# The front half of one attention batch moved into the last memory step, with the memory drain kept whole ahead of the first scores

**Profile.** One profiled execution on the slowest core, in us unless ns is written; L12 is line 12 of the kernel. 1 busy time (PEld: TensorE's weight loads), 2 busy tenths in 40 slices (PEclk: granted clock), 3 DMA queues, 4 the chain that ended last, 5 costly groups with the idle time before them and its releaser, 6 DMA issues.

```text
span 1783.4 us, 31317 instructions
## 1 busy us (share of the span) xinstructions
PE 1590.7 (89%) x10417; PEld 1215.6 (68%) x10417; DVE 993.2 (56%) x3337; ACT 694.9 (39%) x1678; POOL 552.9 (31%) x782
## 2 busy tenths in 40 slices
PE   4898999998739999959999999999997698898999
PEld 3566665665425767648889899899886455555887
DVE  6888888988841000136534444344353478878464
ACT  2555555564412121213334343343342355654422
POOL 3665555554640111022011010120100356553100
PEclk8999999999859999969999999999998799989999
DMA  7433432222123232330000000000000333220000
GB/s 164 121 100 102 122 101 60 76 58 75 64 78 112 76 135 89 132 127 1 1 1 1 2 1 1 2 1 1 1 1 0 82 106 88 56 60 2 12 19 18
DMA packets 140191, 100.26 MB, mean 56 GB/s; under 512 B 21878, under 2 KB 133555, under 8 KB 139776
## 3 DMA queue, kind: packets, MB, share of 16 engines
q1 hardware_dynamic: 131888, 89.54, 17.9%
q0 software_dynamic: 3072, 7.45, 1.1%
q10 hardware_dynamic: 5072, 1.26, 0.5%
HBM read 42.11 MB, written 18.91 MB: 34 GB/s over the span
## 4 chain that ended last, share of the span: by engine, by line
PE 55%; issue 6%; DVE 6%; POOL 5%; ACT 2%; DMA 1%; DVEq 0%; SPq 0%; POOLq 0%; ACTq 0%
PE bank L1542 6%; PE bank L1554 6%; PE bank L1885 5%; PE bank L614 3%; PE bank L604 3%; PE bank L1948 3%; PE bank L1980 3%; POOL psums L904 3%; PE bank L1923 2%; PE bank L1901 2%; PE bank L1978 2%; PE bank L1969 2%; PE bank L1921 2%; PE bank L1990 1%; PE bank L1910 1%
## 5 line engine op out<-in xcount | busy, mean ns | idle before, releaser
L904 POOL TENSOR_TENSOR psums<-arena 128x256 f32<-128x256 f32 x384 | 283.9, 745 | 277.9 <-ACT arena L1380 274.9
L1380 ACT ACTIVATE arena<-bank 128x512 f32<-128x512 f32 (+1 forms) x384 | 212.6, 561 | 277.7 <-PE bank L1107 249.5
L1837 POOL TENSOR_TENSOR arena<-arena,ones 128x256 f32<-128x256 f32 x64 | 46.4, 725 | 457.4 <-ACT arena L2070 457.3
L1088 PE MATMUL bank<-arena 96*128 96x256 bf16 (+1 forms) x768 | 146.7, 275 | 35.6 <-DMA arena<-k_part 15.2
L1107 PE MATMUL bank<-arena 98*128 98x256 bf16 (+1 forms) x768 | 143.7, 269 | 1.5 <-DMA arena<-shift_rows 0.8
L1088 PEld LDWEIGHTS bank<-arena 96*128 96x128 bf16 x768 | 57.7, 100 | 110.5 <-issue 32.8
L1885 PE MATMUL bank<-ctxs,arena 128*128 128x256 f32 (+1 forms) x512 | 120.6, 360 | 0.0
L1542 PE MATMUL bank<-oT,arena 128*128 128x512 f32 x256 | 113.8, 603 | 1.0 <-ACT oT L1566 1.0
L1554 PE MATMUL bank<-arena 128*128 128x256 f32 x512 | 112.6, 380 | 0.7 <-ACT arena L1573 0.7
L711 DVE CUSTOM_DVE_ANT_0 masked<-bank,kmask 128x256 bf16<-128x256 f32 x256 | 96.6, 418 | 28.3 <-PE bank L1088 26.6
L1695 DVE TENSOR_TENSOR arena<-bank,C 128x192 f32<-128x192 f32 x128 | 45.5, 355 | 115.9 <-PE bank L1911 113.2
(11 more groups left out here) (337 smaller groups left out, 3536.3 us busy)
## 6 DMA issues: line engine op xcount, KB each, us to landing
arena<-k_part SPq DMA_DIRECT2D x288, 64.0 KB, 2.4
arena<-q_part SPq DMA_DIRECT2D x282, 64.0 KB, 2.4
arena<-in_L_ffn_w SPq DMA_DIRECT2D x16, 1024.0 KB, 7.8
xe_rows<-arena SPq DMA_DIRECT2D x16, 257.0 KB, 3.9
arena<-xe_rows SPq DMA_DIRECT2D x16, 257.0 KB, 8.8
out_rows<-arena SPq DMA_DIRECT2D x16, 256.0 KB, 3.8
ctxs<-in_ctx SPq DMA_DIRECT2D x16, 256.0 KB, 3.0
arena<-in_L_attn_w_kv SPq DMA_DIRECT2D x2, 1024.0 KB, 4.9
```

Source lines behind the costliest of these rows:

```text
L904: nc.gpsimd.tensor_tensor(psums[:, i % 8, :], probsT[:, i % 8, 0, :], probsT[:, i % 8, 1, :], ALU.add).then_inc(s_ps, 1)
L1088: last = nc.tensor.matmul(bank[i % 2][:, j * cols:(j + 1) * cols], qS[0:STACK, g % 2, head_of(i), j * P:(j + 1) * P], kS[0:STACK, g % 2, h ...
L1380: nc.scalar.activation(to, frm, ACT.Exp).then_inc(s_ex, 1)
```

**Timings so far.**

| what | value |
|---|---|
| time, median of 3 | 1782.9 us |
| the profiled execution's own time | 1785.1 us, span 1783.4 us |
| TensorE matmul (PE) | busy 1590.7 us, 89% of the span |
| VectorE (DVE) | busy 993.2 us, 56% |
| ScalarE (ACT) | busy 694.9 us, 39% |
| GpSimd (POOL) | busy 552.9 us, 31% |
| mean granted clock of TensorE | 0.954 |
| share of PE in the chain that ended last | 55% |

**Reference program.**

```python
# x after the first layer; B = 8, S = 256, D = 256
x = x + _L1_attn_ref(_layernorm(x), ...)                        # the memory
x = x + _L1_xattn_ref(ctx_1024, ctx_1024, _layernorm(x), ...)   # the third attention
x = x + _L1_ffn_ref(_layernorm(x), ...)                         # shared and routed experts

def _L1_attn_ref(seq, ...):                # 8 heads of 128, chunks of 64 tokens
    ...                                    # gradients of a small MLP update its weights by chunk
    vals = jnp.einsum('bhncd,bhnde->bhnce', jax.nn.silu(x), w1)
    vals = _rmsnorm(vals) * (mh_gamma + 1.0)
    vals = vals * gate
    out = vals.transpose(0, 2, 1, 3).reshape(b, n, h * dh) @ w_combine
    return jnp.pad(out, ((0, 0), (c - 1, 0), (0, 0)))[:, :n]

def _L1_xattn_ref(v, k, q, ...):           # 16 heads of 16
    vp, kp, qp = v @ Wv.T + bv, k @ Wk.T + bk, q @ Wq.T + bq
    scores = jnp.einsum('bqhd,bkhd->bhqk', qp, kp) / jnp.sqrt(jnp.float32(D_K))
    attn = jax.nn.softmax(scores, axis=-1)
    return jnp.einsum('bhqk,bkhd->bqhd', attn, vp).reshape(B, S, D_MODEL) @ Wo.T + bo
```

**Patch.** The norm, transposes, projections, splits and stacking transfers of batch 16 (`G3`) are issued in heads 0 to 6 of the last memory step, between that step's own instructions. The norm there covers batches 0 to 5 (group 9), by the integer-seeded root that other groups use; the moments of batches 6 and 7 (group 10) are taken at slot -10 and their root in slots 0 to 2. The drain of batch 7 becomes the head of the third attention's program, all of it ahead of slot -10, with its transposes on two banks by turns and its output in bank 5; the slots now start at -10. The transposed values move from the arena to `psums`, so that the stacks of batch 16 can use the arena, and the fill of ones is made in two halves. The helpers of the front become functions that both stages call, with their content kept except for the waits shown.

```diff
-        valsT = arena[:, 4096:6144].rearrange("p (h s) -> p h s", h=MH)
+        valsT = psums
...
         GROUPS = ((0, 1), (1, B), (0, B // 2), (B // 2, B), (0, 2), (2, 4), (4, 6), (6, 7), (7, 8),
-                  (0, 2), (2, 4), (4, 8))
-        GROUP_NORM = (0, 0, 1, 1, 2, 2, 2, 2, 2, 5, 5, 5)
+                  (0, 6), (6, 8), (0, 2), (2, 4), (4, 8))
+        GROUP_NORM = (0, 0, 1, 1, 2, 2, 2, 2, 2, 4, 4, 5, 5, 5)
...
+        DRAIN = -10
+        MEM = 3
+        G3 = 2 * B
...
-            return range(-26, H * STREAM[first] + 24)
+            return range(DRAIN if first else -26, H * STREAM[first] + 24)
...
+            if first:
+                scale_values(dve, B - 1, 1)
+                for u in range(4):
+                    scale_pair(dve, B - 1, 1, u)
             for s in slots(first):
                 ahead = s + AHEAD
                 if 0 <= ahead < H * STREAM[first]:
                     row_max(base + ahead // H, ahead % H)
+                if first:
+                    if s == DRAIN:
+                        add_read_values(dve, B - 1, bank[5])
+                        group_moments(dve, 4, 10)
+                    if 0 <= s < 3:
+                        group_root(dve, 10, s)
...
                 if (g := due(first, s, -16)) is not None:
-                    query_rest(g, 1)
-                if s == -15 and first:
-                    pool.wait_ge(s_qpart, NPART * (base + 1))
-                    shift_ones(pool, 2)
+                    query_rest(pool, g, 1)
+                if s == DRAIN and first:
+                    add_bias(pool, G3)
+                    pool.wait_ge(s_xb, B * BIASED[NORM[2]] + 1)
+                    pool.wait_ge(m_vp, MH * B)
+                    shift_ones(pool, 6144, 8192, 3)
...
+                sp.wait_ge(m_dpp, MH * B)
+                load_context(sp, G3 + 1)
             for s in slots(first):
...
+            if g == G3:
+                pe.wait_ge(s_gt, 2 * B)
+                pe.wait_ge(s_res, B * MEM + B - 2)
...
                     pe.wait_ge(s_stk[i // 8], NSTACK * (g + 1))
+                if g == G3 and i == 0:
+                    pe.wait_ge(m_a1, 4 * MH * B)
+                    pe.wait_ge(m_yc, MH * B)
...
+                if g == G3 + 1 and i == 0:
+                    pe.wait_ge(s_one, 3)
...
+                if g == G3 and s == 0 and f == 1:
+                    pe.wait_ge(s_res, B * (MEM + 1))
...
+            if first:
+                for u in range(4):
+                    values_transposes(pe, B - 1, u, 1, False, bank[2 + u % 2])
+                pe.wait_ge(s_vta, 4 * B)
+                combine_rows(B - 1, 0, bank[5])
+                combine_rows(B - 1, 1, bank[5]).then_inc(s_my, 1)
             for s in slots(first):
...
             if first:
-                norm_act(act, NORM[first], ACT.Exp)
+                for u in range(4):
+                    copy_values_transposed(act, B - 1, u, bank[2 + u % 2])
+                nc.scalar.activation(tiny[:], ident[:, 0:1], ACT.Exp)
             for s in slots(first):
...
+                    if now and not nxt and i == 0:
+                        group_moments(dve, 4, 9)
+                        group_root(dve, 9, 0)
...
+                    if now and not nxt and i < 2:
+                        group_root(dve, 9, i + 1)
+                    if now and not nxt and i == 1:
+                        normalise_front(dve, G3)
+                    if now and not nxt and i in (5, 6):
+                        key_rest(dve, G3, i - 5)
...
-                        add_residual(b - 1)
-                if not now:
-                    scale_values(b - 1, 1 - par)
-                    for u in range(4):
-                        scale_pair(b - 1, 1 - par, u)
-                    add_residual(b - 1)
...
+                    if b + 1 == B and i in (3, 4):
+                        query_rest(pool, G3, i - 3)
+                    if b + 1 == B and i == 5:
+                        pool.wait_ge(m_t1, at(b, MH, i + 1))
+                        shift_ones(pool, 4096, 6144, 2)
+
...
+
+            pe.wait_ge(s_vs, at(b, 4, u + 1))
+            if to:
+                wait_past(pe, s_vta, at(b, 4, u - 1))
+            elif u:
+                pe.wait_ge(s_vta, at(b, 4, u))
+            elif nxt:
+                pe.wait_ge(s_xTc, at(b + 2, 1, 1, B * XN[MEM]))
+            else:
+                pe.wait_ge(s_xTc, B * XN[4] + 1)
+            for h in (2 * u, 2 * u + 1):
+                for j in range(TJ):
+                    last = nc.tensor.transpose((to or bank[6])[:, (h % 2) * S + j * P:(h % 2) * S + (j + 1) * P], vals[:, par, j, h, :], ident[:])
+            last.then_inc(s_vt, 1)
+
+        def combine_rows(b, j, to):
+
+            for h in range(MH):
+                last = nc.tensor.matmul(to[:, j * D:(j + 1) * D], valsT[:, h, j * P:(j + 1) * P], w_c[:, h, :],
+                                        start=h == 0, stop=h == MH - 1)
+            return last
+
+        def combine_values(pe, b, nxt):
+            pe.wait_ge(s_vta, at(b, 4, 4))
+            if nxt:
+                pe.wait_ge(s_gt, at(b + 2, 2, 2))
+            else:
+                pe.wait_ge(s_vc, G3 + 1)
+            for j in range(TJ):
...
+                    if now and not nxt and i == 2:
+                        front_transposes(pe, G3)
+                        context_transposes(pe, G3)
+                    if now and not nxt and i == 3:
+                        project_q(pe, G3)
+                    if now and not nxt and i == 4:
+                        project_k(pe, G3, bank[7])
+                    if now and not nxt and i == 5:
+                        project_v(pe, G3)
...
                         last.then_inc(m_tp, 1)
-                if not now:
-                    for u in range(4):
-                        values_transposes(b - 1, u, 1 - par, False)
...
+                    if now and not nxt and i == 2:
+                        copy_front(act, G3)
+                        copy_context(act, G3)
+                    if now and not nxt and i == 3:
+                        keep_queries(act, G3)
+                    if now and not nxt and i == 4:
+                        keep_keys(act, G3, bank[7])
+                        next_parts(act, G3, q_part, qT, s_qpart)
+                    if now and not nxt and i == 5:
+                        keep_values(act, G3)
+                        next_parts(act, G3, k_part, kT, s_kpart)
...
+
+        def first_stack_sync(sp):
+
+            sp.wait_ge(m_dpp, MH * (B - 1))
+            load_context(sp, G3)
+            for f in range(DH):
+                stack(sp, G3, f, (0, 1, 2), "k")
+            sp.wait_ge(s_vt, 4 * (B - 1))
+            for f in range(DH):
+                stack(sp, G3, f, (0, 1, 2), "q")
...
-            sp.wait_ge(s_res, B * 4)
+            first_stack_sync(sp)
...
```

More of the change, by code:

```diff
@@ new lines, in group_moments, with group_root, rlink @@
+        def group_moments(dve, n, u):
+            lo, hi = (TJ * b for b in GROUPS[u])
+            dve.wait_ge(s_bst, NT * n + hi)
+            for t in range(lo, hi):
+                nc.vector.bn_aggr(mv[:, t, :], stats[:, t, :]).then_inc(s_agg, 1)
+            dve.wait_ge(s_agg, NT * n + hi)
+        def group_root(dve, u, part):
+            lo, hi = (TJ * b for b in GROUPS[u])
+            done = [0]
+            def rlink(engine_op, *args):
+                done[0] += 1
+                if (done[0] - 1) // 5 == part:
+                    engine_op(*args).then_inc(s_gr, 1)
+                    dve.wait_ge(s_gr, NROOT * u + done[0])
+            I32 = mybir.dt.int32
+            v, r, t_, h = (x[:, lo:hi] for x in (var_eps, rstd, newton, std))
+            rlink(nc.vector.tensor_scalar, v, mv[:, lo:hi, 1], LN_EPS, None, ALU.add)
+            rlink(nc.vector.tensor_scalar, r.bitcast(I32), v.bitcast(I32), 1, None, ALU.logical_shift_right)
+            rlink(nc.vector.tensor_scalar, r.bitcast(I32), r.bitcast(I32), -1.0, float(0x5F3759DF), ALU.mult, ALU.add)
+            rlink(nc.vector.tensor_scalar, h, v, -0.5, None, ALU.mult)
+            for _ in range(3):
+                rlink(nc.vector.tensor_tensor, t_, r, r, ALU.mult)
+                rlink(nc.vector.tensor_tensor, t_, t_, h, ALU.mult)
+                rlink(nc.vector.scalar_tensor_tensor, r, t_, 1.5, r, ALU.add, ALU.mult)
+            rlink(nc.vector.scalar_tensor_tensor, shifted_mean[:, lo:hi], mv[:, lo:hi, 0], -1.0, r, ALU.mult, ALU.mult)
+            assert done[0] == NROOT
@@ L651, in attention_dve, with key_rest @@
+        def key_rest(dve, g, p):
+            dve.wait_ge(s_kpart, NPART * g + 2 * p + 1)
+            if p == 0:
+                nc.vector.tensor_tensor(kT[:], kT[:], k_part[:, 0], ALU.subtract).then_inc(s_kpart, 1)
+            else:
+                nc.vector.tensor_tensor(k_part[:, 2], kT[:], k_part[:, 1], ALU.subtract).then_inc(s_kpart, 1)
         def attention_dve(dve, first):
-            if first:
-                norm_dve(dve, NORM[first])
             base = B * first
```

(130 more changed lines are left out.)

349 lines of the change are left out of this document (114 added, 235 removed).

**Effect.** The edit saved 0.82% of the run time.

The changed kernel takes 1769.65 us (median of 5 runs, 1766.01 to 1771.95) against 1784.77 us of the kernel before (5 runs, 1779.48 to 1786.25): 15.1 us less, ratio 0.9918 with a 95% interval of 0.9898 to 0.9939.

The account below looks back on a forecast made before the run. It took the memory step as TensorE-bound and the passage to the third attention as bound by one serial chain; 25 - 6 - 3 - 2 = 14 us less gave 1769 us, between 1762 and 1777.

Parts of the forecast that it names:

- The removed part: Passage to the third attention and drain: about 25 us removed, 22.7 us of passage and 2 us of drain transposes.
- 22.7 us for the passage: From the end of the last combine to the first scores: scores start behind the combine, so 22.7 us go.
- 2 us for the drain's transposes: In the drain: transposes of 1.10 us each overlap with the copies on two banks, estimated at 2 us.
- the 25 us of the sum: Total removed from passage and drain, about 25 us, from which 6, 3 and 2 us are subtracted.
- The cost in the memory step: Work added to the TensorE-bound memory step: 6.1 us of TensorE plus 3 us for head delays.
- 6.1 us of TensorE: In the memory step: 8 transposes and 24 projection matmuls added at the full clock, 0.9 + 5.2 = 6.1 us.
- 3 us for the norm, ScalarE's copies and GpSimd's remainders together: In the memory step: these sit in fixed order between its own instructions and can each delay a head, 3 us.
- the term of 2 us for VectorE's extra work in the first slots: In the third attention's first slots: VectorE also gets the residual, the moments and a root, costing 2 us.
- VectorE's busy share (31.9 of 40 us): In slots like the first ones: VectorE busy 31.9 of 40 us, cited with the 2 us for its extra work.

**Why the prediction was right, and where a step was not.**

The forecast was 14 us less, 1769 us; measured were 15.1 us less, 1769.65 us.

All times within the kernels are from the profiled executions and are reckoned from the same VectorE copy in the last memory step; the lead is how much earlier the changed kernel does the same work than the kernel before.

**The main cause is that the scores no longer wait for the front of batch 16 and for its transfers.** The front is the transposes, projections and bf16 splits that the first scores of the third attention need, and the transfers stack the splits. Between the end of the last combine and the first scores there were 22.66 us, and now the scores follow the combine at once. With the whole front and its transfers put back behind the combine, the norm and the two banks kept as the change has them, the kernel took 1780.28 us (ratio to the kernel before 0.9971, interval 0.9952 to 0.9990) instead of 1769.65 us (0.9918, interval 0.9898 to 0.9939): 10.6 of the 15.1 us hang on this one placement by the medians, 9.5 us by the ratios, and 8.2 us by the traces at the second matmuls of the scores. The rest, some 4.5 us, is left to the norm, which is gone from the passage between memory and scores, and to the drain on two banks; no run takes these two apart. The trace shows that the norm was more than its own 5.0 us: in the kernel before, TensorE stood idle for it, and the query and key projections behind it took 5.74 us at a granted clock of 0.64, while with the norm gone and the front still behind the combine they took 3.71 us at 1.00.

**Within that, the gain lies in the transfers, not in the arithmetic.** With the stacking transfers alone back behind the combine and all matmuls, copies and splits still in the memory step, the kernel took 1782.63 us, and the first scores came 9.13 us later than in the changed kernel, 9.49 us behind the combine. With the matmuls and copies moved back as well they came 8.34 us later, no worse. TensorE in the memory step is full, so its work there costs what it saves in the passage: 5.7 us more in the step against some 5 us less behind the combine (14.7 us from combine to scores with the whole front there, 9.5 us with the stacks alone). The queue in the memory step is nearly empty, and the step was as long with the stacks in it as without (75.53 and 75.51 us), so they cost nothing there. The Trainium skill has this as a rule (DMA: Bandwidth & Descriptors, Rules for kernel authors): issue a transfer early, compute, and wait for it late, so that its fixed cost is overlapped. The trace agrees: issued behind the combine, eleven issues of about 0.6 us and a landing of 2.39 us stood alone on the chain. But the stacks carry what the front computes, so they could not have been moved without it.

**The removed part was sized right.** The forecast took 22.7 us for the passage and 2 us for the drain's transposes, which take turns on two banks instead of one. From the close of the last head to the end of the combine it was 21.54 us and is 19.56 us, 1.98 us less; together with the passage 24.6 us against the 25 us of the sum. That the 2 us came out is in part luck: from the first transpose to the combine the two banks saved 2.86 us, and 0.6 us were lost again in the scaling ahead of the transposes, where a VectorE step took 0.73 us instead of 0.19 us beside GpSimd's fill of ones, and 0.3 us in the combine, 9.56 us instead of 9.25 us.

**The cost in the memory step was right in its sum, and only half right in its causes.** Forecast were 6.1 us of TensorE and 3 us for the norm, ScalarE's copies and GpSimd's remainders together; the eight heads of the last memory step grew by 8.54 us. (The leads below leave out 0.59 us of this, which lie ahead of the copy that they are reckoned from.) The heads with the transposes and projections grew by 5.66 us, a little less than their own matmuls, so no cost of ScalarE's copies or GpSimd's remainders shows. The heads with the norm grew by 2.88 us, and with the 14-step root (the reciprocal square root of the norm) cut to one step by only 0.54 us: VectorE, idle for about half of the step, still delays a head when a chain of small dependent steps stands ahead of the head's own work.

**The step that missed is the term of 2 us for VectorE's extra work in the first slots.** The first slots cost 5.4 us: the lead shrank from 16.85 us at the first scores to 15.11 us at the second matmuls, and to 11.45 us at the third shift of batch 16 (the step that turns the row maxima of four heads into the offset of their exponentials). In the first piece the residual, statistics and moments of batch 7 stand between the first row maxima; but 0.96 of its 1.74 us are one projection that took 2.98 us at a granted clock of 0.61 instead of 2.02 us at 0.93, soon after TensorE had waited 2.12 us for a row maximum. In the second piece stands the root of batches 6 and 7. TensorE waits there 3.83 us for one row maximum, against 1.02 us in the kernel before. The forecast looked at VectorE's busy share (31.9 of 40 us) and named no wait that the work would lengthen; but TensorE waits here for the row maximum of a head, and the ten steps of the root that stand ahead of the third shift, 3.38 us, were paid in full. The four behind it, 2.57 us, stand beside a projection on TensorE, and the lead fell by only 0.1 us more. With the root moved 33 heads later, to slots 33 to 35, 3.5 us came back at the old place and 5.2 us were lost at the new one, in part at a granted clock of 0.85 and 0.89, and the kernel took 1778.34 us: the root costs at both places, since at both a shift stands behind it that TensorE waits for, and the later place is no better.

**Some of it came back later, which the forecast didn't have.** From the third shift of batch 16 to the end of the span the changed kernel gains 2.05 us in the two traces compared. So the closeness of 14 to 15.1 us is in part luck: this gain stood against the 3.4 us by which the first slots were sized too low. From the last memory step on the two traces show 12.9 us (13.5 us from the copy to the end, less the 0.59 us ahead of it); the rest of the 15.1 us is not traced to any piece, and the interval of the ratio, 10.9 to 18.2 us, covers both figures. The stretches at 1.2 GHz fall at other places in each profiled execution, and the mean granted clock is 0.957 after and 0.954 before; whether this part would repeat was not tried.

**What to carry to other kernels.**

Where a stage bound by one engine borders on a passage bound by a chain, first move what uses idle resources across, here the transfers: they were worth some 9 us and cost nothing, while the matmuls that had to be moved with them paid for their place. Price an insertion on an engine with spare time by the wait that it stands ahead of, not by the engine's busy share; 13 small dependent VectorE steps cost 2.3 us in one stage, and a chain of 14 cost 3.5 us or more in the other, though VectorE had room in both, and nearly nothing for those of its steps that stood beside a long piece of TensorE work. When a transfer is moved later, look at what is queued behind it: context rows issued behind 24 stacks delayed the second matmuls by another 3.6 to 4.6 us, in two pairs of kernels that differ in this order alone. And an idle stretch of TensorE can cost beyond its own length, as the projections at a granted clock of 0.64 show.

**What the runs showed of the hardware.**

Small VectorE steps ran several times longer beside a GpSimd instruction, and ended with it. A TENSOR_SCALAR of 128x4 took 0.17 us with GpSimd idle and 1.08 us from 1404.96 us on, which ends at 1406.04 us; the GpSimd TENSOR_TENSOR beside it ends at 1406.01 us. Two more such pairs in the changed kernel's timeline, of VectorE and GpSimd:

```profile
1370.38 1.80 POOL L862 MEMSET arena<- 2x2048 f32 x1 [14.12 <-PE bank L1990]
...
1371.48 0.73 DVE L1691 TENSOR_SCALAR rms_h<-ssq 128x16 f32<-128x16 f32 x1 [0.76 <-ACT sq_out L2105]
1372.25 0.17 DVE L1691 TENSOR_SCALAR rms<-rms_h 128x16 int32<-128x16 int32 x1
...
1411.34 1.27 POOL L869 TENSOR_TENSOR X<-X,bo 128x512 f32<-128x512 f32 x1
...
1411.43 1.19 DVE L650 SCALAR_TENSOR_TENSOR rstd<-newton,rstd 128x4 f32<-128x4 f32 x1
```

The memset ends at 1372.18 us and the VectorE step at 1372.21 us; the bias ends at 1412.61 us and the VectorE step at 1412.62 us. The first of these stands in the drain of the memory, on the path, and costs 0.54 us there (0.73 us against 0.19 us in the kernel before, where no fill ran beside it). The Trainium skill (SBUF — State Buffer, SBUF: two separate sides) says that VectorE and GpSimd share one pair of ports as an exclusive lock. It holds for VectorE operations in a two-port mode, and for those with two inputs in SBUF where the GpSimd operation reads SBUF; the one that comes second waits for the whole instruction of the other, by the same section. These rows agree as far as the ends go; in which mode the steps ran they do not show. The root's price among the scores includes GpSimd's work beside it: its 14 steps were busy for 5.95 us, where most of them took 0.15 to 0.17 us with GpSimd idle; what it would be with GpSimd idle was not tried.
